# Attention with exact row maxima: the causal masks of a pair's banks of maxima are put behind all products of the pair

## The edit

The masks of all banks of a pair are issued behind the last ring product of the pair (behind the projection too, where pair 11 has one) and ahead of the pair's scores. Unmasked banks are still signalled with their product; masked banks are signalled with their masks, on a semaphore of their own, and VectorE waits for the one or the other. VectorE's order of banks is unchanged. The scores are split into two functions that issue the same instructions in the same order as before. The set-up, which treats single banks through `max_bank`, keeps product and masks together.

```diff
+MAX_MASKED = [any(g[4] for g in segments) for segments in MAXES]
+MASKED = [any(g[0] >= TPB * STRIPS[j][0] for j in (2 * p, 2 * p + 1) for g in STRIPS[j][1]) for p in range(NPAIR)]
...
-        s_mm = sem("max_bank_scored")
+        s_mm = [sem("max_bank_scored"), sem("max_bank_masked")]
...
             def reduce_bank(g, k):
                 m = RING[k][1]
-                wait(dve, s_mm, g.count(NM, m + 1))
+                masked = MAX_MASKED[m]
+                wait(dve, s_mm[masked], g.count(MAX_MASKED.count(masked), MAX_MASKED[:m + 1].count(masked)))
...
-            def max_bank(g, k):
+            def max_products(g, k):
...
-                first = True
-                for qt, k0, w, col, diagonal in MAXES[m]:
+                for n, (qt, k0, w, col, diagonal) in enumerate(MAXES[m]):
                     mm = pe.matmul(ring(k)[:, col:col + w], Qx[0:KA, g.par, qt * P:(qt + 1) * P],
-                                   Kx[0:KA, g.par, k0:k0 + w], start=first, stop=True, skip_group_check=True)
-                    first = False
+                                   Kx[0:KA, g.par, k0:k0 + w], start=(n == 0), stop=True, skip_group_check=True)
+                if not MAX_MASKED[m]:
+                    mm.then_inc(s_mm[0], 1)
+
+            def max_masks(k):
+                m = RING[k][1]
                 for qt, k0, w, col, diagonal in MAXES[m]:
                     if diagonal:
                         mm = pe.matmul(ring(k)[:, col + w - P:col + w], eye16[:], maskq[:], start=False, stop=True,
                                        skip_group_check=True)
-                mm.then_inc(s_mm, 1)
+                if MAX_MASKED[m]:
+                    mm.then_inc(s_mm[1], 1)
+
+            def max_bank(g, k):
+                max_products(g, k)
+                max_masks(k)
...
+                    ring_products(h, p, maximum, placing, projecting)
+                    if not maximum:
+                        output_products(p)
+                    if maximum and (index(h) or p >= AHEAD):
+                        for k in RING_AT[p]:
+                            if RING[k][0] == "max":
+                                max_masks(k)
+                    if scoring:
+                        score_products(scored, ahead % NPAIR)
+                        score_masks(ahead % NPAIR)
```

More of the change, by code:

```diff
@@ L680, in output_weights, with lows @@
                                       ALU.add).then_inc(s_x2, 1)
+            def lows(h, p, attend, maximum):
+                for j in (2 * p, 2 * p + 1):
+                    if attend and j < NS and low_by(h, j) == 0:
+                        weights_low(dve, h, j)
+                    elif maximum and j >= NS and low_by(h.plus(1), j - NS) == 0:
+                        weights_low(dve, h.plus(1), j - NS)
             def slot(h, attend, maximum, placing, projecting):
@@ L697, in slot @@
                         maxima(h.plus(1))
[L698 to L702, removed]
+                    lows(h, p + LOW_LEAD, attend, maximum)
                     for g, b in blocks_at(LOW_AT, p, h, projecting, attend and placing):
@@ L1180, in turn_maxima, with score_products @@
                 pe.transpose(ring(k)[0:NT, 0:P], mx[:], eye[:]).then_inc(s_mt, 1)
-            def score(h, p):
+            def score_products(h, p, signal=True):
                 if p == 0:
@@ L1197, in score, with score_masks @@
                                        skip_group_check=True)
+                if signal and not MASKED[p]:
+                    mm.then_inc(s_sc, 1)
+            def score_masks(p, signals=1):
                 for j in (2 * p, 2 * p + 1):
@@ L1203, in score @@
                                            skip_group_check=True)
-                mm.then_inc(s_sc, 1)
+                if MASKED[p]:
+                    mm.then_inc(s_sc, signals)
+            def score(h, p):
+                score_products(h, p)
+                score_masks(p)
             def weigh(h, j):
@@ L1229, in weigh, with ring_products, output_products @@
                 mm.then_inc(s_pv, 1)
+            def ring_products(h, p, maximum, placing, projecting):
+                for k in RING_AT[p] if index(h) or p >= AHEAD else ():
+                    kind, n = RING[k]
+                    if kind == "max" and maximum:
+                        ring_free(h, k, projecting, placing and index(h) > 0)
+                        max_products(h.plus(1), k)
+                    elif kind == "turn" and maximum:
+                        ring_free(h, k, projecting, placing and index(h) > 0)
+                        turn_maxima(h.plus(1), k)
+                    elif kind == "proj" and projecting:
+                        ring_free(h, k, projecting, placing and index(h) > 0)
+                        project(h.plus(3), n, ring(k))
+            def output_products(p):
+                if p == OUTPUT_AT[0]:
+                    pe.wait_ge(s_neg, ALL["neg"])
+                    pe.wait_ge(s_ld_wo, 16)
+                    pe.wait_ge(s_ld, 16 * len(late_loads))
+                    for c in range(8):
+                        mm = pe.matmul(ring(0)[0:1, 0:D], bvc[:, c:c + 1], wo_f[:, c * D:(c + 1) * D],
+                                       start=(c == 0), stop=(c == 7))
+                    mm.then_inc(s_bvo, 1)
+                if p == OUTPUT_AT[2]:
+                    pe.wait_ge(s_brow, 2)
+                    pe.matmul(ring(1)[:, 0:D], ones[0:1, :], brow[:, 1, :], start=True, stop=True).then_inc(s_bias, 1)
             def slot(h, attend, maximum, placing, projecting):
@@ L1234, in slot @@
                         weigh(h, 2 * p)
[L1235 to L1265, removed]
@@ L1266, in slot @@
-                if maximum and not attend:
-                    for p in range(SCORE_LEAD):
-                        score(h.plus(1), p)
+                    ahead = p + SCORE_LEAD
+                    scored = h if ahead < NPAIR else h.plus(1)
+                    scoring = ahead < NPAIR or maximum
+                    ring_products(h, p, maximum, placing, projecting)
[5 more added lines that the diff above has]
+                                max_masks(k)
@@ L1271, in bound_values @@
+                    if scoring:
+                        score_products(scored, ahead % NPAIR)
+                        score_masks(ahead % NPAIR)
+                    if not PARTED[p]:
+                        weigh(h, 2 * p)
+                    weigh(h, 2 * p + 1)
             def bound_values():
```

## The program it belongs to

```python
scores = jnp.einsum('bhqd,bhkd->bhqk', q, k) / jnp.sqrt(jnp.float32(f))   # q, k after rope; s = 2048, dh = 64
scores = scores + alibi[None]
scores = jnp.where(causal == 0, -1000000000.0, scores)
weights = jax.nn.softmax(scores, axis=-1)
attn = jnp.einsum('bhqk,bhkd->bhqd', weights, v).transpose(0, 2, 1, 3)
```

## Baseline

| | before |
|---|---|
| time, median of 3 | 1067.06 us (1066.41 to 1067.65) |
| profiled execution | 1066.27 us, span 1064.5 us |
| TensorE matmul busy | 1007.2 us, 95% |
| VectorE busy | 915.8 us, 86% |
| ScalarE busy | 791.6 us, 74% |
| GpSimd busy | 741.6 us, 70% |
| chain that ended last | PE 47%, POOL 27%, issue 15%, DVE 7%, ACT 2% |
| L1169, products of the maxima | 640, 207.5 us busy |
| L1174, their masks | 256 |
| idle of VectorE before L613, ended by L1174 | 11.2 us |

### Profiler output for the unedited kernel

One profiled execution on the slowest core, in us unless ns is written; L12 is line 12 of the kernel. 1 busy time (PEld: TensorE's weight loads), 2 busy tenths in 40 slices (PEclk: granted clock), 3 DMA queues, 4 the chain that ended last, 5 costly groups with the idle time before them and its releaser, 6 DMA issues.

```text
span 1064.5 us, 26710 instructions
## 1 busy us (share of the span) xinstructions
PE 1007.2 (95%) x10372; PEld 793.5 (75%) x10372; DVE 915.8 (86%) x1547; ACT 791.6 (74%) x992; POOL 741.6 (70%) x620
## 2 busy tenths in 40 slices
PE   4688999999999999999999999999999988999997
PEld 2455777887778787777887778787887856878776
DVE  7877799999999999999999999997757667888887
ACT  4474877778787877877778787877788677888885
POOL 3366889989899998989989899997778682000000
PEclk9896999999999999999999999998999999999999
DMA  8387343716435362553715445362730554023100
GB/s 219 116 276 163 78 118 59 155 41 126 93 74 144 49 139 67 100 121 55 154 40 127 103 64 137 57 136 61 202 122 20 219 88 73 13 77 59 31 11 10
DMA packets 141072, 106.37 MB, mean 100 GB/s; under 512 B 112361, under 2 KB 116978, under 8 KB 140178
## 3 DMA queue, kind: packets, MB, share of 16 engines
q1 hardware_dynamic: 140946, 104.67, 42.5%
HBM read 36.28 MB, written 17.89 MB: 51 GB/s over the span
## 4 chain that ended last, share of the span: by engine, by line
PE 47%; POOL 27%; issue 15%; DVE 7%; ACT 2%; DMA 1%; POOLq 0%; SPq 0%; DVEq 0%; ACTq 0%
POOL prob_lo L480 22%; PE psB L1169 8%; PE psA L1193 5%; PE psA L1196 5%; POOL qk L1013 3%; PE psB L1223 3%; PE psB L1225 3%; PE psA L1403 3%; PE psB L1227 3%; PE psB L1419 3%; PE psB L1421 2%; PE psA L1405 2%; PE psA L1404 2%; PE psB L1420 2%; DVE mxp L613 2%
## 5 line engine op out<-in xcount | busy, mean ns | idle before, releaser
L480 POOL TENSOR_TENSOR prob_lo<-prob,prob_hi 128x512 f16<-128x512 f32 x468 | 552.5, 1205 | 67.4 <-ACT prob L878 63.6
L877 ACT ACTIVATE prob_hi<-psA 128x1024 f16<-128x1024 f32 (+1 forms) x288 | 281.9, 979 | 156.7 <-PE psA L1196 84.2
L613 DVE TENSOR_REDUCE mxp<-psB 128x1 f32<-128x512 f32 (+3 forms) x640 | 347.7, 600 | 22.6 <-PE psB L1174 11.2
L878 ACT ACTIVATE prob<-psA 128x1024 f32<-128x1024 f32 (+1 forms) x288 | 280.7, 975 | 0.0
L1193 PE MATMUL psA<-Qx,Kx 69*128 69x512 f32 (+3 forms) x640 | 241.6, 382 | 3.0 <-ACT prob L878 2.2
L1223 PEld LDWEIGHTS psB<-v,prob_hi 128*128 128x128 f16 x2176 | 201.1, 96 | 57.6 <-issue 27.5
L1223 PE MATMUL psB<-v,prob_hi 128*128 128x65 f16 x2176 | 235.9, 194 | 8.2 <-POOL prob_lo L480 6.5
L1225 PE MATMUL psB<-v,prob_hi 128*128 128x64 f16 x2176 | 234.8, 196 | 0.0
L1227 PE MATMUL psB<-v,prob_lo 128*128 128x65 f16 x2176 | 233.1, 192 | 0.0
L1196 PE MATMUL psA<-Ql,Kl 128*128 128x512 f32 (+3 forms) x640 | 230.6, 371 | 0.0
L1169 PE MATMUL psB<-Kx,Qx 68*128 68x512 f32 (+3 forms) x640 | 207.5, 414 | 4.9 <-DVE mxp L613 3.4
(11 more groups left out here) (186 smaller groups left out, 1440.8 us busy)
## 6 DMA issues: line engine op xcount, KB each, us to landing
Kl<-qk_parts SPq DMA_DIRECT2D x128, 128.0 KB, 3.0
Ql<-qk_parts SPq DMA_DIRECT2D x64, 192.0 KB, 3.3
Kx<-qk_parts SPq DMA_DIRECT2D x64, 128.0 KB
v<-v_scratch SPq DMA_DIRECT2D x32, 256.0 KB, 5.6
att_scratch<-att SPq DMA_DIRECT2D x14, 512.0 KB, 4.1
Qx<-qk_parts SPq DMA_DIRECT2D x32, 192.0 KB
v_scratch<-prob_hi SPq DMA_DIRECT2D x16, 256.0 KB, 2.5
v_scratch<-prob_lo SPq DMA_DIRECT2D x16, 256.0 KB, 2.7
```

Of the source, the lines that this page charges most:

```text
L480: engine.tensor_tensor(strip(prob_lo, h, j), prob[:, j % (2 * NP), c0:c1], strip(prob_hi, h, j), ALU.subtract).then_inc(s_pl[low_by(h, j)], 1)
L613: red = dve.tensor_reduce(mxp[:, qt, k0 // TB:k0 // TB + 1], ring(k)[:, col:col + w], AX.X, ALU.max)
L877: act.activation(prob_hi[:, 2 * n:2 * n + 2, :].rearrange("p a b -> p (a b)")[:, c0:c1], scores, ACT.Exp)
L878: act.activation(prob[:, 2 * (p % NP):2 * (p % NP) + 2, :].rearrange("p a b -> p (a b)")[:, c0:c1], scores, ACT.Exp).then_inc(s_exp, 1)
```

## A guess before measuring

A steady head was taken as bound by GpSimd until about 520 us, TensorE's products until about 543, then GpSimd again. With the stall mostly absorbed, 1067.06 - 2.4 gave about 1064.6 us, range 1061.0 to 1068.0.

## Timing with the edit

Run time went up by 0.9%.

The changed kernel takes 1077.35 us (median of 7, 1072.67 to 1080.79) against 1067.06 us before (median of 7, 1065.22 to 1072.71). The ratio is 1.009, with a 95% interval of 1.0064 to 1.0117. So it is slower by about 10 us, where 2.4 us less were forecast.

The account below looks back on a forecast made before the run.

Parts of the forecast that it names:

- a later mask costs it nothing: Pairs 0, 2, 6, 12: masked banks signalled up to 2 x 0.23 us later, at no expected cost, VectorE mostly coming later anyway.
- The stall: Pair 11: last bank masked about 0.8 us later, VectorE has one 0.6 us reduction meanwhile and stalls about 0.4 us.
- the strongest way to the slow side: Pair 11's stall delays maxima, turn and scores in 15 heads: 6 us against 2.4 gained, about 1070.5 us; slower: chance 0.14.
- the stall is mostly absorbed, since pair 12 starts over a microsecond later: Likeliest case for pair 11's stall of about 0.4 us: mostly absorbed before pair 12, so the 2.4 us gain stays.
- no cost from pair 2: Pair 2's masked banks, signalled up to 2 x 0.23 us later, were expected to cost nothing on VectorE.
- The gain: TensorE, pairs 0, 2, 6, 12: one mask-to-product step fewer each, 4.8 us over 15 heads, 2.4 us of it on the path.
- 0.08 us for each step from a mask to a product: TensorE: a full fp32 product takes 0.31 us behind a bf16 mask, 0.23 behind another product, so some 0.08 us more.
- 2.4 us of it on the path (pairs 2 and 6): Pairs 2 and 6 lie on TensorE's stretch of the chain: 2 x 0.08 x 15 = 2.4 us gained.

## Afterwards

### Why the prediction was wrong

**The main cause of the loss** is the mask of pair 11's last bank, which the change puts behind a whole projection. With this mask put back ahead of the projection, and all other moves kept, the kernel took 1066.44 us (ratio 0.9999, 0.9985 to 1.0012) where the full change takes 1077.35. With this move alone, on the kernel before, it took 1074.51 us against 1067.36, a ratio of 1.0068 (1.0052 to 1.0084).

**What bounds the kernel.** The prediction put TensorE and GpSimd on the path and took VectorE as an engine that mostly comes late anyway, so that a later mask costs it nothing. For pairs 0, 3, 6 and 12 that held: moved alone, they left the time where it was (ratio 0.9994, 0.9983 to 1.0005). It failed to follow that an engine that comes late to its work has nothing to give back later. From pair 11 to the maxima of the head VectorE's timeline has no idle time, so whatever it loses there, the maxima come later by.

**The stall.** The prediction saw it, sized it at about 0.4 us a head and named it as the strongest way to the slow side, at 1070.5 us (its own terms add up to 1070.7). It measured 0.53 us: the projection waits for VectorE's reduction of an earlier bank, then takes 0.50 + 0.23 + 0.23 us, and the mask comes behind it, while VectorE has one reduction of 0.6 us to fill the time. The size of the stall was nearly right.

**The step that failed** is "the stall is mostly absorbed, since pair 12 starts over a microsecond later". That looked at the next user of the ring, which indeed wasn't held up. It did not look at the next places where others wait for the end of VectorE's queue. With the one mask moved, the maxima came 0.62 us later in each head, and each steady head became 0.62 us longer, 46.25 and not 45.63 us: nothing was absorbed, and the kernel took 7.15 us more.

The delay went by two ways. The first is the turning of the maxima in pair 13: in the kernel before the maxima were ready at 505.89 us for a turning at 506.04, and with the mask late TensorE waited 0.47 us more there in each of 13 heads (7.3 us in all, 1.2 of them as before). With the turning put behind the next scores this wait was gone, and the late mask cost 0.34 us a head. The second way is GpSimd's sum of the rope terms of the next projected block, which stands on the chain: with the one mask late it waited 1.47 us for VectorE and not 0.90. VectorE had 0.66 us of idle time ahead of that rope, but its low part behind the maxima took 1.40 us in place of 0.68 and used it up. So the turning carries about half of the loss and this way the rest. That the rest is the sum's wait is read from the traces; no run removed it.

**What else the full change costs.** It took 1077.35 us and pair 11's mask alone 1074.51. In the profiled execution of the full change VectorE's low part after pair 2 took 2.31 us in 5 of 13 heads, where it took 0.78 before, and four of these heads, whose length can be compared, took 46.88 to 47.06 us and not 46.18 to 46.25. At about 0.65 us each, five make an estimated 3 us. The prediction expected no cost from pair 2. Moved alone, pair 2's masks cost nothing measurable (ratio 0.9991, 0.9978 to 1.0004), and this low part took at most 1.69 us.

**The gain.** The prediction counted 0.08 us for each step from a mask to a product, and 2.4 us of it on the path (pairs 2 and 6). The step was sized right. In pair 2 the products and masks take 0.78 us before, from 523.03 to 523.81, and 0.71 us after, from 530.66 to 531.37. But with all pairs moved except pair 11 the ratio was 0.9999, and 2.4 us of gain lie outside its interval. So this term failed as well: what TensorE saves did not reach the time. It went partly into other waits: the weight loads for the products of the maxima were held back by VectorE's reductions for 30.9 us before and for 37.0 us with all pairs but 11 moved. That this is where the gain went is argued from these two numbers, not shown by a run.

**What stays open.** Why pair 2's low part takes 2.31 us in some heads and 1.66 in the others isn't settled, and neither is in how many heads it does so in the executions without a profile. With all pairs but 11 moved, the profiled execution had five such heads and took 1070.54 us, the slowest of ten, where the median is 1066.44; the other nine may have fewer, which no trace shows.

### What to carry to other kernels

Before a small instruction is moved behind a larger one on an in-order engine, look at who waits for its signal, and follow that engine's timeline on until it either has idle time or someone waits for it: a delay of a consumer that is behind its work is not absorbed, it is handed on to the next place where its queue is awaited. Here 0.62 us of delay became 0.62 us of every head. Where the larger instruction itself waits for that consumer, the two engines wait for each other in turn, and the delay is the whole round. Grouping the short masks behind products of one kind brought nothing measurable here; putting one of them behind something long brought the loss.

### What the runs showed of the hardware

The same VectorE operation on two inputs from SBUF takes very different times depending on when it starts, with GpSimd busy in both cases (its low parts follow each other without a gap for at least 8.48 us from 519.97 in the kernel before, and for 9.59 us from 527.60 in the changed one). The low part of the weights after pair 2, in the kernel before and then in the changed one:

```profile
524.89 0.78 DVE L480 TENSOR_TENSOR prob_lo<-prob,prob_hi 128x512 f16<-128x512 f32 x1
```

```profile
532.75 2.31 DVE L483 TENSOR_TENSOR prob_lo<-prob,prob_hi 128x512 f16<-128x512 f32 x1
```

The 2.31 us stand in 5 of 13 heads of the changed kernel, and 1.64 to 1.67 us in the others. In the same way the low part behind the maxima took 0.68 us before and 1.40 us with pair 11's mask late, while the reductions from PSUM kept their mean of 600 ns. With pair 2 alone moved, VectorE's low parts took 115.5 us in all and not 104.5. The Trainium skill, page "SBUF — State Buffer", section "Who interferes with whom", says that a VectorE instruction with two SBUF inputs contends with a GpSimd instruction that reads SBUF, that the order of issue decides which of the two blocks, and that a reduction never contends. The traces agree: the operations that stretched have two inputs in SBUF, and the reductions did not stretch. They don't show which of the two was blocked. A shift of VectorE's queue by a few tenths of a microsecond can thus add 0.7 to 1.5 us to a single operation or take it away.

The step from a bf16 mask to an fp32 product costs 0.07 to 0.08 us here, and the weight loads of the two differ by about as much, 95 ns: 98 ns (the median) for the mask's bf16 identity and 193 ns for an fp32 operand of the same 128 columns. The loads of the masks in the kernel before (shortest, median and longest in ns):

```profile
L1174 PEld LDWEIGHTS psB<-maskq,eye x256: 96/98/147, 57.2 to 777.5; 128*128 128x128 bf16 x128
```

The Trainium skill, page "TensorE: Matmul & The Clock Gate", section "Weight-path perf modes — Fast Weight Load (FWL) and DoubleRow", says that the fast weight load is on for 128 weights of a type that isn't fp32. This case's 98 against 193 ns agrees.
